# A state-space block and a mixture of experts in one kernel: the scan rebuilt around PSUM, in passes of one channel half

## The edit

A step now handles one state of one channel half of a whole sequence (512 columns), or both halves of half a sequence: 8 passes of 16, 128 steps. ScalarE writes the decays into a ring of three PSUM banks, the scan overwrites them there, one VectorE product with C (broadcast over partitions by a DMA) moves the states to SBUF, and TensorE's transposes add up in one PSUM bank that starts with xc times a diagonal of D. GpSimd makes `dbx` for two steps at once. The gating by silu(z) is done with tokens on partitions, and its result turned back. An FFN unit is one gate and one up bank, single instead of doubled (in the split blocks one unit holds both hidden halves): 72 units for 90. GpSimd multiplies four units of five by up. Norms a and c go to GpSimd, b to ScalarE; routing uses max and max_index, with the rest on GpSimd and ScalarE.

```diff
-BLOCKS = ((0, 0, TILES), (1, 0, TILES), (2, 0, TILES), (3, 0, TILES // 2), (3, TILES // 2, TILES))
-STEPS = len(BLOCKS) * D_STATE
+PASSES = tuple((s, (c,), 0, TILES) for s in range(SEQS - 1) for c in range(HALVES)) + (
+    (SEQS - 1, (0, 1), 0, TILES // 2), (SEQS - 1, (0, 1), TILES // 2, TILES))
+STEPS = len(PASSES) * D_STATE
...
+UNIT_SLOTS = ((*range(42, 51), *range(55, 64)), (*range(74, 83), *range(87, 96)), tuple(range(106, 124)),
+              tuple(range(124, 133)), tuple(range(139, 148)))
...
+def on_pool(v):
+    return v % 5 != 4
...
-        gate_ps = [bank("gate_ps0"), bank("gate_ps1")]
-        up_ps = [bank("up_ps0"), bank("up_ps1")]
-        down_ps = bank("down_ps")
-        turn_ps = [bank("turn_ps0"), bank("turn_ps1")]
-        misc_ps = bank("misc_ps")
+        da = [bank(f"da{i}") for i in range(DA_RING)]
+        y_ps = bank("y_ps")
+        g_ps = bank("g_ps")
+        u_ps = bank("u_ps")
+        d_ps = bank("d_ps")
+        m_ps = bank("m_ps")
...
+            def add_states(m):
...
+                if n == 0:
+                    if p == 0:
+                        pe.wait_ge(diag_ready, HALVES)
+                    else:
+                        pe.wait_ge(gated, p)
...
+                    for i, (c, t) in enumerate(chunks):
+                        nc.tensor.matmul(y_ps[:, i * P:(i + 1) * P], xc[:, c, t * P:(t + 1) * P], d_diag[:, c, :],
+                                         start=(i == 0), stop=False, skip_group_check=True)
+                pe.wait_ge(hc_ready, m + 1)
+                for i in range(len(chunks)):
+                    final = nc.tensor.matmul(y_ps[:, i * P:(i + 1) * P], hc[:, m % 2, i * P:(i + 1) * P], ident[:],
+                                             is_transpose=True, start=False, stop=(n == D_STATE - 1),
+                                             skip_group_check=True)
+                final.then_inc(summed, 1)
...
+            def decay(m):
...
+                if m >= DA_RING:
+                    act.wait_ge(hc_ready, m - DA_RING + 1)
...
+                    final = nc.scalar.activation(da[m % DA_RING][:, i * size:(i + 1) * size],
+                                                 dt[:, rot(s, c), pass_tokens(p)], ACT.Exp,
+                                                 scale=a_neg[:, c, n:n + 1])
...
+            def scan(m):
...
+                    final = nc.vector.tensor_tensor_scan(da[m % DA_RING][:, cols_i], da[m % DA_RING][:, cols_i],
+                                                         dbx[:, m // 2 % 2, m % 2, cols_i],
+                                                         carry[:, n, c:c + 1] if p == CARRY_TO else 0.0,
+                                                         ALU.mult, ALU.add)
...
-                    nc.vector.scalar_tensor_tensor(out=acc[:, s % 2, t, :],
-                                                   in0=turn_ps[bank][:, i * D_INNER:(i + 1) * D_INNER],
-                                                   scalar=c_tok[:, s % 2, t, n:n + 1], in1=acc[:, s % 2, t, :],
-                                                   op0=ALU.mult, op1=ALU.add).then_inc(summed, 1)
+            def weigh(m):
...
+                if m >= 2:
+                    dve.wait_ge(summed, m - 1)
...
+                    nc.vector.tensor_tensor(hc[:, m % 2, :], da[m % DA_RING][:], bc[:, 0, n, :],
+                                            ALU.mult).then_inc(hc_ready, 1)
...
+            for g in range(FIRST_SLOT, LAST_SLOT):
+                if 0 <= g < STEPS:
+                    scan(g)
+                for b, q in units_at(g - 1):
+                    gate_mul(b, q)
+                if 0 <= g < STEPS:
+                    weigh(g)
+                if (p := pass_done_at(g, 0)) is not None:
...
+                    dve.wait_ge(summed, D_STATE * (p + 1))
...
+                        nc.vector.tensor_tensor(part, part, y_ps[:], ALU.mult).then_inc(gated, 1)
...
+            def inject(m):
...
+                if m >= 4:
+                    pool.wait_ge(scanned, m - 2)
...
+                    nc.gpsimd.tensor_tensor(dbx[:, m // 2 % 2], u[:, r:r + 1, :].to_broadcast([P, 2, TOKENS]),
+                                            bc[:, 1, n:n + 2, :], ALU.mult).then_inc(dbx_ready, 1)
...
+            def normalise(kind, s, tiles):
+                for t in tiles:
+                    final = nc.gpsimd.tensor_scalar(x2[:, t, :], x[:, s, t, :], minus_mean[kind][:, t:t + 1],
+                                                    rs[kind][:, t:t + 1], ALU.add, ALU.mult)
+                return final
```

More of the change, by code:

```diff
@@ L42 @@
[L42 to L61, removed]
@@ L73 @@
[L73 to L83, removed]
@@ L96 @@
[L96 to L115, removed]
@@ L118, in units_at @@
[L118 to L125, removed]
+DA_RING = 3
+ROT = 3
+UNIT_RING = 4
+PIECES = ((0, 2), (2, 4), (4, 8), (8, 12), (12, 16))
+(PRE_STATS, PRE_NORM, PRE_TURN, PRE_CONV0A, PRE_CONV0B, PRE_CONV1A, PRE_CONV1B, PRE_GATE, PRE_SILU, PRE_GSILU,
+ PRE_DBL, PRE_DT0, PRE_DT1, PRE_SOFT0, PRE_SOFT1, PRE_U0, PRE_U1) = range(17)
@@ L128, in tiles_of @@
+DOWN_GAP = 2
+FIN_STATS, FIN_NORM, FIN_ADD = 2, 3, 4
+UNITS = [(b, q) for b in range(len(BLOCKS)) for q in range(len(UNIT_SLOTS[b]))]
+UNIT_NO = {u: v for v, u in enumerate(UNITS)}
+SPLIT_SLOTS = (2, 4, 6, 8, 12, 14, 16, 18)
+SPLIT_COLS = 2 * FFNS * D_FF // len(SPLIT_SLOTS)
+UP_LOAD = 10
+FIRST_SLOT = PRE_FIRST[PRE_STATS]
 def tiles_of(b):
@@ L134, in tile_slice, with wide @@
     return slice(*BLOCKS[b][1:])
+def wide(b):
+    return len(tiles_of(b)) == TILES
 def token_slice(b):
     return slice(BLOCKS[b][1] * P, BLOCKS[b][2] * P)
[L141 to L155, removed]
@@ L158, in summed_from, with pass_tokens, rot, halves_before @@
[L158 to L173, removed]
+def pass_tokens(p):
+    return slice(PASSES[p][2] * P, PASSES[p][3] * P)
+def rot(s, c):
+    return (HALVES * s + c) % ROT
+def halves_before(p):
+    return HALVES * PASSES[p][0] + PASSES[p][1][-1] + 1
@@ new lines, in end_of, with pre_at, post_at, pass_done_at @@
+def end_of(b):
+    return D_STATE * (LAST_PASS[b] + 1)
+def pre_at(g, stage):
+    if PRE_FIRST[stage] == g:
+        return 0
+    return next((s for s in range(1, SEQS) if 2 * D_STATE * s + PRE_OTHER[stage] == g), None)
+def post_at(g, stage):
+    return next((b for b in range(len(BLOCKS)) if end_of(b) + POST[stage] == g), None)
+def pass_done_at(g, gap):
+    return next((p for p in range(len(PASSES)) if D_STATE * (p + 1) + gap == g), None)
+def units_at(g):
+    return [(b, q) for b, q in UNITS if UNIT_SLOTS[b][q] == g]
@@ new lines, in units_of, with down_slot, downs_at, down_no @@
+def units_of(b, e):
+    return [(b, 2 * e), (b, 2 * e + 1)] if wide(b) else [(b, e)]
+def down_slot(b, e):
+    g = UNIT_SLOTS[b][units_of(b, e)[-1][1]] + DOWN_GAP
+    for s in range(2, SEQS):
+        base = 2 * D_STATE * s
+        if base + PRE_OTHER[PRE_CONV1A] < g <= base + PRE_OTHER[PRE_SILU]:
+            return base + PRE_OTHER[PRE_SILU] + 1
+    return g
+def downs_at(g):
+    return [(b, e) for b in range(len(BLOCKS)) for e in range(FFNS) if down_slot(b, e) == g]
+def down_no(b, e):
+    return FFNS * b + e
@@ new lines, in fin_at, with pool_units, dve_units, bank_turns @@
+def fin_at(g, gap):
+    return next((b for b in range(len(BLOCKS)) if down_slot(b, FFNS - 1) + gap == g), None)
+LAST_SLOT = max(down_slot(len(BLOCKS) - 1, FFNS - 1) + FIN_ADD, STEPS) + 1
+def on_pool(v):
+    return v % 5 != 4
+def pool_units(v):
+    return sum(on_pool(i) for i in range(v))
+def dve_units(v):
+    return v - pool_units(v)
+def bank_turns():
+    m, d, gu = [], [], []
+    for g in range(FIRST_SLOT, LAST_SLOT):
+        if (p := pass_done_at(g, 1)) is not None:
+            m.append(("y", p))
+        if (s := pre_at(g, PRE_TURN)) is not None:
+            m.append(("xn", s))
+        if (b := post_at(g, POST_X2_TURN)) is not None:
+            m.append(("x2", b))
+        if (b := post_at(g, POST_LOGITS)) is not None:
+            m.append(("lg", b))
+        for u in units_at(g):
+            gu.append(("unit", *u))
+        for u in downs_at(g):
+            d.append(("down", *u))
+        if (s := pre_at(g, PRE_CONV0A)) is not None:
+            m.append(("conv", s))
+        if (s := pre_at(g, PRE_CONV1A)) is not None:
+            d.append(("conv", s))
+        if (s := pre_at(g, PRE_GATE)) is not None:
+            gu.append(("gate", s))
+        if (s := pre_at(g, PRE_DBL)) is not None:
+            m.append(("dbl", s))
+        if (s := pre_at(g, PRE_DT0)) is not None:
+            m.append(("dt", s))
+        if (s := pre_at(g, PRE_DT1)) is not None:
+            d.append(("dt", s))
+        if (b := post_at(g, POST_OUT)) is not None:
+            m.append(("out", b))
+    return [{k: i for i, k in enumerate(of)} for of in (m, d, gu)]
@@ L176, in build @@
+M_TURN, D_TURN, GU_TURN = bank_turns()
 def build(nc, x_in, cols, w_in, conv_t, w_x, w_dt, w_out, router_t, bias_r, gate_t, up_t, down_t,
-          b_scratch, out):
```

(187 more changed lines are left out.)

1074 lines of the change are left out of this document (416 added, 658 removed).

## What the kernel has to compute

```python
def mamba(x):                      # x: 4 x 512 x 128
    xs, z = split(x @ W_in)        # 256 channels each
    xc = silu(causal_conv4(xs) + conv_b)
    dbl = xc @ W_x                 # 64 for dt, 16 B, 16 C
    dt = softplus(dbl[..., :64] @ W_dt + b_dt)
    dA = exp(dt[..., None] * -exp(A_log))
    dBx = (dt * xc)[..., None] * Bm[:, :, None, :]
    h_t = dA_t * h_(t-1) + dBx_t   # per channel and state, over the tokens
    y = einsum('bdn,bn->bd', h_t, C_t) + xc * D_param
    return (y * silu(z)) @ W_out
def ffn(x):
    comb = softmax of the 2 largest of softmax(x @ router.T + bias)
    return swiglu(x, shared) + sum_e comb[e] * swiglu(x, expert_e)   # D_FF 256
x = x + layernorm(mamba(layernorm(x)))
x = x + layernorm(ffn(layernorm(x)))
```

## Where the time went without the edit

| what | value |
|---|---|
| median of 3 runs | 539.81 us (539.65 to 540.4) |
| profiled execution: span | 535.3 us |
| VectorE (DVE) busy | 471.9 us, 88% |
| GpSimd (POOL) busy | 361.8 us, 68% |
| TensorE (PE) busy | 361.3 us, 67% |
| ScalarE (ACT) busy | 303.0 us, 57% |
| chain that ended last | DVE 33%, PE 27%, issue 20%, POOL 12%, ACT 6% |
| transposes of states | x512, first at 38.1 us, last at 487.6 us |

### Profiler output for the unedited kernel

How to read it: one execution, slowest core, us unless ns; L and a number is a source line. 1 busy time by engine, 2 the same in 40 slices (tenths; PEclk the granted TensorE clock), 3 DMA queues, 4 the chain that set the end, 5 groups by cost and what they waited for, 6 DMA issues and landing times.

```text
span 535.3 us, 6601 instructions
## 1 busy us (share of the span) xinstructions
PE 361.3 (67%) x1960; PEld 292.6 (55%) x1960; DVE 471.9 (88%) x827; ACT 303.0 (57%) x616; POOL 361.8 (68%) x240
## 2 busy tenths in 40 slices
PE   2812348853438788686588869776787786477894
PEld 1512335432426567565566548665576675467784
DVE  4079999999798998997989999999999999997773
ACT  3473267784117758773357669754537663454563
POOL 1056493579785544999975539986858888566564
PEclk9955568566659988898878969898979897889998
DMA  3094010212010022010110200122021202000000
GB/s 92 18 370 183 1 80 0 91 70 72 7 78 2 0 81 80 0 66 14 39 41 2 81 0 21 78 80 80 1 78 50 97 33 80 0 0 21 2 9 12
DMA packets 5858, 28.26 MB, mean 53 GB/s; under 512 B 1088, under 2 KB 1664, under 8 KB 2880
## 3 DMA queue, kind: packets, MB, share of 16 engines
q1 hardware_dynamic: 5824, 27.85, 14.0%
HBM read 26.67 MB, written 1.18 MB: 52 GB/s over the span
## 4 chain that ended last, share of the span: by engine, by line
DVE 33%; PE 27%; issue 20%; POOL 12%; ACT 6%; DMA 1%; DVEq 0%; POOLq 0%; SPq 0%; ACTq 0%
DVE acc L921 7%; PE gate_ps L486 7%; DVE h L896 6%; PE down_ps L528 6%; PE up_ps L486 6%; POOL dbx L1194 5%; DVE h L904 4%; PE turn_ps L477 3%; DVE work L940 3%; DVE x L878 2%; ACT da L673 2%; POOL y L1249 2%; POOL u L1243 2%; DVE work L954 1%; PE misc_ps L643 1%
## 5 line engine op out<-in xcount | busy, mean ns | idle before, releaser
L1194 POOL TENSOR_TENSOR dbx<-u,b_all 128x1024 f32<-128x1024 f32 (+1 forms) x79 | 179.7, 2282 | 58.8 <-DVE h L896 30.6
L477 PE MATMUL turn_ps<-ident,h 128*128 128x128 f32 x512 | 94.4, 332 | 75.9 <-DVE acc L921 52.7
L896 DVE TENSOR_TENSOR_SCAN h<-da,dbx 128x1024 f32<-128x1024 f32 x48 | 132.6, 2764 | 0.8 <-ACT da L673 0.7
L477 PEld LDWEIGHTS turn_ps<-ident,h 128*128 128x128 f32 x512 | 73.1, 170 | 97.9 <-DVE h L896 58.2
L673 ACT ACTIVATE da<-dt,a_neg 128x511 f32<-128x511 f32 (+2 forms) x160 | 92.6, 635 | 43.2 <-DVE h L896 38.3
L1216 POOL TENSOR_TENSOR work<-work 128x512 f32<-128x512 f32 (+1 forms) x63 | 67.7, 1084 | 61.6 <-DVE work L940 54.0
L921 DVE SCALAR_TENSOR_TENSOR acc<-turn_ps,c_tok,acc 128x256 f32<-128x256 f32 x240 | 101.1, 471 | 3.7 <-PE turn_ps L477 3.7
L528 PE MATMUL down_ps<-down_sb,work 128*128 128x128 f32 x576 | 75.1, 283 | 10.0 <-ACT ffn_one L739 4.6
L715 ACT ACTIVATE work<-gate_ps 128x512 f32<-128x512 f32 (+1 forms) x90 | 45.9, 510 | 62.2 <-PE up_ps L486 61.4
L528 PEld LDWEIGHTS down_ps<-down_sb,work 128*128 128x128 f32 x576 | 72.6, 199 | 14.0 <-issue 8.4
L486 PE MATMUL gate_ps<-x2t_hi,ffn_hi 128*128 128x512 f32 (+1 forms) x90 | 41.8, 464 | 29.8 <-DVE work L940 15.5
(11 more groups left out here) (182 smaller groups left out, 630.2 us busy)
## 6 DMA issues: line engine op xcount, KB each, us to landing
b_all<-b_scratch SPq DMA_DIRECT2D x20, 1024.0 KB, 4.7
work<-gate_t SPq DMA_DIRECT2D x1, 1152.0 KB, 9.7
work<-up_t SPq DMA_DIRECT2D x1, 1152.0 KB, 11.9
down_sb<-down_t SPq DMA_DIRECT2D x1, 1152.0 KB, 14.3
x<-x_in SPq DMA_DIRECT2D x4, 256.0 KB, 10.7
out<-ffn_sum SPq DMA_DIRECT2D x3, 256.0 KB, 2.2
work<-conv_t SPq DMA_DIRECT2D x1, 512.0 KB, 5.1
work<-w_in SPq DMA_DIRECT2D x1, 256.0 KB, 2.7
```

Source lines behind the costliest of these rows:

```text
L477: last = nc.tensor.transpose(turn_ps[bank][:, i * D_INNER + c * P:i * D_INNER + (c + 1) * P], h[:, m % 2, c, t * P:(t + 1) * P], ident[:])
L896: nc.vector.tensor_tensor_scan(flat(h[:, m % 2]), flat(da[:, m % DA_RING]), flat(dbx[:, m % DA_RING]), 0.0, ALU.mult, ALU.add).then_inc(sc ...
L1194: nc.gpsimd.tensor_tensor(dbx[:, m % DA_RING, :, sl], u[:, :, sl], b_all[:, m % B_RING:m % B_RING + 1, sl] .to_broadcast([P, HALVES, sl.st ...
```

## Forecast, written ahead of the run

VectorE was taken as the bound, busy 471.9 of 535.3 us. The sum: 33 us before the first scan, 147 for steps without units, 191 with, about 35 for norms, gating and preparation, about 60 tail: 466, rounded to 470, range 430 to 518.

## On the chip

New time over old: 0.949, so faster.

With the change the kernel takes 512.23 us (median of 4 runs, 511.12 to 513.41), against 539.98 us before on the same chip: ratio 0.949, 95% interval 0.947 to 0.951, or 27.8 us faster. The profiled execution after has a span of 511.3 us.

A forecast was written before the change was run, and what follows sets the result against it.

The forecast's parts named there:

- The cause of the gain: VectorE's scans and products: part of its 471.9 us busy is waiting, as it and GpSimd shut each other out of SBUF.
- The ordinary steps: Steps between first scan and tail: 70 without FFN units at 2.1 us, 147; 58 with units at 3.3 us, 191.
- The 3.3 us: A step with an FFN unit: GpSimd needs 2.9 us; 3.3 us taken with three engines close and rings of two or three.
- The first scan: Start of the kernel: 33 us pass before the first scan.
- about 35 us for norms, gating at eight pass ends and preparation: Added to the steps' time: about 35 us for norms, gating at eight pass ends and preparation, without working.
- The tail: End of the kernel: about 60 us, set against the dense last 55 us of the kernel before.
- TensorE's work hardly changes: TensorE over the whole kernel: its work stays nearly the same, with transposes still 512.
- The way to the other side: Unit steps paced at 4.6 us by GpSimd's added work or single gate and up banks: about 545 us; slower 0.10.

## Review

### Why the prediction was right in its direction and wrong in its size

The change made the kernel faster by 27.8 us (539.98 to 512.23). The forecast was 470 us in a range of 430 to 518: the direction was right and the range wide enough, but a gain of 70 us was promised and 40% of it found.

**The cause of the gain was read rightly.** The prediction took VectorE to be the bound, and part of its 471.9 us to be waiting inside instructions: VectorE and GpSimd shut each other out when both read two operands from SBUF. With the scan's first operand put back into SBUF (a constant tile, all waits and other work as after the change) the kernel took 586.06 us: 73.8 us more than with the change, and 8.8% more than before. The mean scan of 512 columns went from 1.22 to 1.80 us and GpSimd's product from 2.37 to 2.72 us. Of the 72 such scans that began while a GpSimd instruction ran, 68 ended 1.03 to 1.16 us after it; the 24 others took 1.22 us. The end of these collisions, by one operand in PSUM, is the main cause of the outcome, and worth more than all that was gained: without it the rebuilt kernel is slower than the old one by 47.5 us (586.06 against 538.57 us on the same chip).

The Trainium skill says the same on the page "SBUF — State Buffer", section "Who interferes with whom": a VectorE instruction with two SBUF inputs contends with a GpSimd instruction that reads SBUF, and one with at most one SBUF input does not, as long as it is in none of VectorE's 2-port modes. The trace agrees for the scan: beside GpSimd's product it took 1.22 us with one SBUF operand, and 2.97 us with two.

**The ordinary steps were sized well.** The forecast was 2.1 us for a step without an FFN unit and 3.3 us for one with. The medians of the intervals between scans are 1.88 and 3.19 us. The 3.3 us was taken and not summed up (its terms gave 2.9 us for GpSimd), so some of its closeness is luck. The first scan, put at 33 us, began at 32.5.

**The step that failed is the term of "about 35 us for norms, gating at eight pass ends and preparation".** The 127 intervals from the first scan to the last took 408.5 us; 71 at 2.1 and 56 at 3.3 us are 334, so this term was 75 us, twice its size. (Against the medians it is 96 us.) The prediction gives no working for it, but 35 us is about what these stages cost in VectorE's own instructions: from the first to the last scan VectorE was busy 305.0 us, all but about 27 us of that with scans, C products and gate and up products. It left little for waits, and VectorE was idle for 103.5 us, 92 of them in 46 long steps, more than 0.7 us over 1.9 or 3.2 us each. Of the idle time 42.3 us went by before ScalarE's tanh, and 21.3 us before ScalarE's copies of the normed and turned tokens. In the trace such stages stop an engine's in-order list while the others wait: while the softplus stage held ScalarE for 4.9 us, TensorE waited 5.7 and VectorE 5.8 us. With the exponential and the logarithm left out for three sequences the kernel took 499.21 us, 13.0 us less, while TensorE had as much to do. That accounts for about a third of the 40 us by which the term was too small; for the rest the cause was read from the trace, and no run separates it from TensorE's load and the single gate bank. Before the change such stops hardly reached VectorE: it was busy 88% of the span, and its 48 full-size scans waited 0.8 us in all.

**The tail was mis-sized too**: about 60 us allowed, 70 us found from the last scan's start (441.0) to the end of the span (511.3). The 60 us were set against a stretch with a granted clock of 0.97; here it was 0.83.

**"TensorE's work hardly changes" was true and missed its consequence.** Its busy time went from 361.3 to 368.5 us, but with VectorE out of the way it leads the chain of waits. With half of the experts' down products left out TensorE lost 31.7 us of busy time, and the kernel took 496.95 us, 15.3 us less.

**The way to the other side happened only in part.** The prediction named GpSimd's new load and the single gate and up banks as what might pace the unit steps at 4.6 us; they came to 3.86 us in the mean. A second gate bank is worth 9.6 us (506.34 against 515.96 us, both with one constant set of decays; about 8 us when the two chips' difference is taken off). Moving two norms from GpSimd back to VectorE cost 16.2 us (528.40 us): VectorE had to wait for GpSimd's reciprocal roots, and eight of its 32 norm instructions were held by GpSimd's instructions, for 14 us in sum. As placed in that run, GpSimd was the better home for them; what they cost there isn't shown.

What stays open: the three savings (15.3, 13.0 and 9.6 us) were measured one at a time and need not add up. The long steps around the transposes of the normed tokens and the router's products (5.9 and 4.9 us where 1.9 is usual) were seen in the trace, and leaving them out was not tried. Nor was the work taken off VectorE (the 240 sums, the routing) put back by itself, so its share of the gain has no price.

### What to carry to other kernels

Where VectorE and GpSimd both run long instructions on SBUF operands, look for VectorE instructions that end just as GpSimd's do; giving one operand a place in PSUM was worth 73.8 us here, more than the whole gain of 27.8 us. Once the saturated engine is relieved, price each preparation stage by how long it stops an in-order list that others wait on, not by its own instructions: the medians here were right, and the term for the long steps, 40 us too small, took more than half of the expected gain. Before moving a stage to an idle engine, look at what that engine's list would have to wait for there, and at what its instructions would meet: a norm of 0.33 us took 2.36 us on VectorE beside GpSimd's product.

### What the runs showed of the hardware that was not expected

After the 5.7 us in which TensorE stood idle, its clock had fallen. The next products of 512 columns, after the change:

```profile
205.92 0.63 PE L488 MATMUL g_ps<-x2t_lo,ffn_hi 128*128 128x512 f32 x1
206.35 0.63 PE L488 MATMUL g_ps<-x2t_hi,ffn_lo 128*128 128x512 f32 x1
```

and the same two with the softplus cut short:

```profile
199.73 0.40 PE L488 MATMUL g_ps<-x2t_lo,ffn_hi 128*128 128x512 f32 x1
...
199.97 0.40 PE L488 MATMUL g_ps<-x2t_hi,ffn_lo 128*128 128x512 f32 x1
```

They follow each other after 0.43 us in the first and 0.24 us in the second. The granted clock was 0.51 from 205.3 to 211.2 us in the first, the 1.2 GHz level, and 1.00 from 199.3 to 205.0 us in the second, the 2.4 GHz level. So a long step costs more than its wait: the 16 down products behind it took 3.38 us, against 1.95 us at the full clock.

An instruction with a single SBUF tensor can be held by GpSimd too. With two norms moved back to VectorE, eight of the 32 norm instructions (128 columns, one tensor and two numbers per partition) took 1.3 to 2.4 us in place of 0.33 us, each ending 0.08 to 0.09 us after the GpSimd instruction that it had met. The instructions that take the statistics of 128 columns also read one tensor in SBUF; 34 of the 48 that did so in that run began beside GpSimd, and none took more than 0.29 us. What sets the two apart the runs don't show.
